# Reordering the opening of a graph layer: copies of turned exponentials ahead, the gram's addition last, transposes alternated, four clears moved

**Trace summary.** The page is one execution under the profiler, slowest core; times in us unless marked ns, Lnnn a source line. Parts: engine busy times, 40 slices in busy tenths (PEclk is TensorE's granted clock), DMA queues, the critical chain, the costliest instruction groups (busy, mean ns, idle before and its releaser), DMA issues. The chain is left out here.

```text
span 2201.4 us, 38923 instructions
## 1 busy us (share of the span) xinstructions
PE 1911.4 (87%) x10190; PEld 1576.4 (72%) x10190; DVE 1529.9 (69%) x3522; ACT 1310.0 (60%) x2336; POOL 1441.8 (65%) x989
## 2 busy tenths in 40 slices
PE   3687999999989988998999889998993587799988
PEld 2466788778877776877777778777783465688878
DVE  6654777777767766776777677677662467899955
ACT  2333776777667667765766577667662365456623
POOL 2111888888888888888888888888887460355500
PEclk9898999999999999999999999999996697899999
DMA  8656888988798889888987888888886953000012
GB/s 276 267 222 220 159 159 151 183 150 155 140 189 155 140 152 178 157 158 153 176 156 144 160 160 157 152 173 152 152 134 90 310 177 117 11 0 0 0 31 97
DMA packets 288967, 325.46 MB, mean 148 GB/s; under 512 B 30102, under 2 KB 251705, under 8 KB 288672
## 3 DMA queue, kind: packets, MB, share of 16 engines
q0 software_dynamic: 112896, 102.81, 37.8%
q1 hardware_dynamic: 170094, 216.13, 30.8%
q10 hardware_dynamic: 5746, 3.90, 0.7%
HBM read 167.64 MB, written 154.97 MB: 147 GB/s over the span
## 5 line engine op out<-in xcount | busy, mean ns | idle before, releaser
L903 POOL DMA_INDIRECT sums<-summed,out_idx x784 | 1239.9, 1582 | 293.5 <-issue 209.3
L957 PE MATMUL bank<-wf,hidT 128*128 128x256 f32 x3136 | 800.6, 383 | 0.0
L957 PEld LDWEIGHTS bank<-wf,hidT 128*128 128x128 f32 x3136 | 546.3, 192 | 54.6
L1048 ACT ACTIVATE hidT<-bank,bf 128x512 f32<-128x512 f32 x392 | 269.8, 688 | 257.3 <-PE bank L935 252.6
L1143 DVE TENSOR_TENSOR msg_low<-msg,msg_high 128x512 fp32r<-128x512 f32 x392 | 272.1, 694 | 180.4 <-ACT msg_high L1068 180.4
L1174 DVE TENSOR_TENSOR msg<-bank,gathered 128x512 f32<-128x512 f32 x392 | 269.3, 687 | 105.9 <-PE bank L957 99.0
L1068 ACT ACTIVATE msg_high<-msg 128x512 fp32r<-128x512 f32 x392 | 247.3, 631 | 93.1 <-DVE msg L1174 90.0
L955 PE MATMUL bank<-gnn_bf_halves,ones 128*128 128x256 f32 x784 | 297.9, 380 | 0.0
L1056 ACT ACTIVATE summed<-pair 128x516 f32<-128x516 f32 x392 | 230.4, 588 | 66.7 <-DMA sums<-summed,out_idx 65.2
L1075 ACT ACTIVATE gathered<-bank 128x512 f32<-128x512 f32 x392 | 231.9, 592 | 51.4 <-issue 28.0
L945 PE MATMUL bank<-window,spread 128*128 128x256 f32 x784 | 194.5, 330 | 67.6 <-DVE spread L1138 38.9
(11 more groups left out here) (333 smaller groups left out, 2806.1 us busy)
## 6 DMA issues: line engine op xcount, KB each, us to landing
window<-xn_halves SPq DMA_DIRECT2D x392, 128.0 KB
sums<-gate SPq DMA_DIRECT2D x32, 800.0 KB, 10.0
id_row<-id_rows SPq DMA_DIRECT2D x98, 256.0 KB, 4.9
attr<-attr_rows SPq DMA_DIRECT2D x98, 256.0 KB, 4.4
xn_halves<-xn_halves SPq DMA_DIRECT2D x7, 1792.0 KB, 6.6
id_row<-id_rows SPq DMA_DIRECT2D x98, 128.0 KB
sums<-summed,out_idx POOLq DMA_INDIRECT x784
res<-sums SPq DMA_DIRECT2D x24, 512.0 KB, 8.8
```

The lines of the kernel that those rows point to most:

```text
L903: nc.gpsimd.indirect_dma_start(g.sums_dram[k], bass.IndirectOffsetOnAxis(ap=out_idx[:, ET * c + t:ET * c + t + 1], axis=0), summed[c % 2][ ...
L957: mm = T.matmul(out, hidT[:, j // 2, f, ds((2 * (j % 2) + t) * P, P)], g.wf2[:, f, :], start=False, stop=f == CB - 1)
L1048: A.activation(hidT[:, h, f, :], hps[:], ACT.Silu, bias=g.bf1[:, f:f + 1]).then_inc(hid_ready, 1)
```

**Starting point.**

| what | value |
|---|---|
| median of 3 runs | 2204.8 us (2203.82 to 2208.07) |
| span of the profiled execution (the page gives no other time for it) | 2201.4 us |
| PE / DVE / ACT / POOL busy | 87% / 69% / 60% / 65% of the span |
| granted PE clock, mean | 0.952 of full speed |
| 100 to 120 us: PE busy, granted clock, DMA share | 16.12 us, 0.76, 0.75 |
| 160 to 180 us: PE busy, granted clock, DMA share | 19.55 us, 1.00, 0.92 |

**Task.**

```python
xn = _layernorm(x, axis=-1)
...
    k = jax.nn.softmax(k, axis=1)
    context = jnp.einsum('bnhd,bnhv->bhdv', k, v)
    out = jnp.einsum('bnhd,bhdv->bnhv', q, context).reshape(b, n, c)
...
    msg = x[col] * filt
    agg = jax.ops.segment_sum(msg, row, num_segments=x.shape[0])
```

**Patch.** In VectorE's list a group k used to run: add the gram of group k-2, statistics of k+2, normalise k+1, small preparations, copy the turned exponentials of k-1, maxima of k. It now runs: copy the exponentials of k-1, statistics of k+2, maxima of k, normalise k+1, small preparations, add the gram of k-1 (in the first group: normalise, statistics, maxima). TensorE alternates a quarter of `turn_x` with a quarter of `turn_e` instead of doing one after the other. Four of the 32 clearing transfers are issued right behind the loads of x, before the first store of halves. ScalarE runs a one-element exponential after each square root, on a small tile that VectorE sets to zero first.

```diff
+            early = len(pieces) // 8
+            for t, n in pieces[:early]:
+                clear(t, n)
+            pieces = pieces[early:]
...
-            def turn_x(k):
+            def turn_x(k, n):
...
-            def turn_e(k):
+            def turn_e(k, n):
...
             for k in range(NG):
-                turn_x(k)
+                for n in range(4):
+                    turn_x(k, n)
+                    if k:
+                        turn_e(k - 1, n)
                 if k == 0:
                     pe.wait_ge(weights_in, ALL_WEIGHTS)
-                if k:
-                    turn_e(k - 1)
                 k_product(k)
...
-            turn_e(NG - 1)
+            for n in range(4):
+                turn_e(NG - 1, n)
...
                 A.activation(here, here, ACT.Sqrt).then_inc(std_ready, 1)
+                A.activation(warm[:, k:k + 1], warm[:, NG:NG + 1], ACT.Exp)
...
+            act.wait_ge(cleared, CLEAR_WARM)
             root(0)
...
+            V.memset(warm[:], 0.0).then_inc(cleared, 1)
...
             for k in range(NG):
-                if k >= 2:
-                    add_group(k - 2)
+                if k:
+                    copy_e(k - 1)
+                else:
+                    normalise(1)
                 if k + 2 < NG:
                     row_stats(k + 2)
-                if k + 1 < NG:
+                maxima(k)
+                if k and k + 1 < NG:
                     normalise(k + 1)
...
                 if k:
-                    copy_e(k - 1)
-                maxima(k)
-            add_group(NG - 2)
+                    add_group(k - 1)
             copy_e(NG - 1)
```

More of the change, by code:

```diff
@@ L165, in opening @@
     var2 = sb("xn_var", [P, NT], F32)
+    warm = sb("warm", [1, NG + 1], F32)
     r2_rows = sb("r2_by_tile", [NT, P], F32)
@@ L201, in opening @@
     cleared, filled = sem("a_cleared"), sem("a_filled")
-    CLEAR_TAIL, CLEAR_WF1, CLEAR_BIAS, CLEAR_ONES, CLEAR_MASK, CLEAR_HEADS = 1, 2, 5, 6, 7, 11
+    CLEAR_WARM, CLEAR_TAIL, CLEAR_WF1, CLEAR_BIAS, CLEAR_ONES, CLEAR_MASK, CLEAR_HEADS = 1, 2, 3, 6, 7, 8, 12
     FILL_ZEROS, FILL_SQUARES, FILL_IDENT, FILL_COLS, FILL_SRC = 1, 3, 4, 7, 8
@@ L298, in _ @@
             T = nc.tensor
-            def turn_x(k):
[L302 to L310, removed]
+            def turn_x(k, n):
+                if n == 0:
+                    pe.wait_ge(xn_ready, (k + 1) * GT)
+                if 4 * k + n >= 2:
+                    pe.wait_ge(xT_ready, 4 * k + n - 1)
+                for i, t in enumerate(pair_tiles(n)):
+                    for b in range(CB):
+                        mm = T.transpose(turn[n % 2][:, ds((i * CB + b) * P, P)], x[:, k * GT + t, ds(b * P, P)],
+                                         g.ident[:])
+                mm.then_inc(turned, 1)
             def k_product(k):
@@ L322, in k_product @@
                     mm.then_inc(k_made, 1)
-            def turn_e(k):
[L326 to L333, removed]
+            def turn_e(k, n):
+                pe.wait_ge(k_exp, 4 * k + (2 if n == 0 else 4))
+                for i, t in enumerate(pair_tiles(n)):
+                    rows = rows_of(k * GT + t)
+                    for f in range(CB):
+                        mm = T.transpose(kps[n][0:rows, ds((i * CB + f) * P, P)], e_col[:, f, ds(t * P, rows)],
+                                         g.ident[:])
+                mm.then_inc(e_turned, 1)
             def gram_group(k):
```

**Predicted.** The opening was taken as bound by a chain around each seven-tile group, not an engine. Groups lose 27 to 31 us, the table saves 1 to 2, clears may cost 2 or 3: about 29 less, 2176 us, range 2168 to 2192.

**Outcome.** New time over old: 0.9843, so faster.

| | before | after |
|---|---|---|
| median of the runs compared | 2205.5 us | 2170.1 us (2165.8, 2170.1, 2172.3) |
| ratio | | 0.9843, 95% interval 0.9823 to 0.9863 |
| span of the profiled execution | 2201.4 us | 2164.0 us (its own time 2165.75 us) |
| first load of the message stage | 190.58 us | 151.67 us |
| first scatter of the message stage | 211.98 us | 173.82 us |

A fourth run of the changed kernel took 3773.72 us, for a reason that no trace shows, and is left out. The kernel is 1.6% faster. The opening alone ends 38.9 us earlier, and what follows takes as long as before: from the message stage's first load to the end 2010.8 us before, 2012.3 after.

What follows compares the result with a forecast made beforehand.

Steps and rivals of the forecast that it cites:

- The cause: In the opening's groups, the copy of the turned exponentials came behind statistics and normalisation; TensorE idled 8.50 us for it.
- The half clock: In the opening, TensorE starts at half clock after idling: first eight products 6.12 us, second eight 3.17.
- The clash of VectorE and GpSimd: In the opening's fourth group, seven normalisations take 5.93 us because GpSimd's subtraction runs beside them; the new order avoids it.
- The size: Third to fifth groups fall from 80.6 us to 50 to 54, so 27 to 31 go; later stages start about 29 earlier.
- the length of a group: In the opening, a group left with TensorE's own work takes 16.5 to 18 us; before, the fourth took 27.25.
- The small terms at the start: At the opening's start: warmed exponential table saves 1 to 2 us, early clears may cost 2 or 3.
- the early clears: At the opening's start, clears in front of the small identifier store that ScalarE awaits may cost 2 or 3 us.
- the warmed exponential table: In the opening's first group, having the exponential table warmed saves 1 to 2 us.
- The way in which it might have been slower: Stores and clears, squeezed into 30 us less, run short of DMA time; up to 2212 us, slower with chance 0.03.

**Why the prediction was right, and which of its steps missed.**

**The cause.** The main cause of the gain is that VectorE's list no longer holds the copy of the turned exponentials behind the statistics and the normalisation. Before, TensorE had made its transposes and then stood still for 9.63, 8.50 and 7.56 us in the third to fifth groups until that copy freed the banks and brought the data; after, it waited 0.81 us in all for it in the same three groups. The first and last of these waits before, then the three groups after:

```profile
76.45 6.06 PE L320 MATMUL bank<-xT,wqkv 128*128 128x448 f32 x8 [9.63 <-DVE e_node L488]
...
129.94 4.92 PE L320 MATMUL bank<-xT,wqkv 128*128 128x448 f32 x8 [7.56 <-DVE e_node L488]
```

```profile
79.43 3.24 PE L325 MATMUL bank<-xT,wqkv 128*128 128x448 f32 x8 [0.81 <-DVE e_node L496]
...
94.61 3.17 PE L325 MATMUL bank<-xT,wqkv 128*128 128x448 f32 x8
...
109.84 3.17 PE L325 MATMUL bank<-xT,wqkv 128*128 128x448 f32 x8
```

By the starts of GpSimd's subtraction, one in each group, these three groups took 34.1 us less, and the idle time accounts for 24.9 of them. With VectorE's order changed and nothing else, the opening ended 34.9 us earlier, of 38.9 with all parts; with the copy alone moved ahead, 28.8.

**The half clock.** The prediction had the first eight products at half clock after the wait, and at full clock without it. That held. Before, they took 6.06, 6.12 and 4.92 us, after 3.24, 3.17 and 3.17 us, with a granted clock of 0.76 (100 to 120 us) before and 1.00 after. This is 7.5 us more, so idle time and clock explain 32.4 of 34.1. Clearing away part of the wait did not bring the clock back: with GpSimd's subtraction put late and nothing else, the wait fell in two groups, to 4.91 and 3.98 us, and the first eight products still took 5.98 and 4.93.

**The clash of VectorE and GpSimd.** The prediction put the 5.93 us of the seven normalisations down to GpSimd's subtraction beside them. That was right. In the fourth group the subtraction ran from 95.91 to 99.87 us. The first of the seven normalisations, begun at 96.02, took 4.00 us, to just behind that end; the seven were done at 101.95, where alone they take 2.35 us in all. The Trainium skill, "SBUF — State Buffer", section "Who interferes with whom", describes an exclusive lock: "Whoever issues first gets the shared pair for the whole instruction; the other **fully blocks**". The trace agrees: one operation waited for GpSimd's end, and the six behind it kept their usual pace (1.93 us). The page says this of VectorE's two-port modes; in which mode the normalisation ran, no run here shows. But as a cause the clash is the smaller one: with the subtraction alone put behind the normalisation, the opening ended 8.6 us earlier. That run left a clash of the subtraction with a small preparation in the third group, so the whole would be about 12 us (an estimate). Nor did the change remove it. In the kernel after, a sum over 128x7 numbers ran into the subtraction of the third group instead:

```profile
65.25 3.97 POOL L298 TENSOR_TENSOR xn_halves<-x_rows_a,xn_halves 128x1792 fp32r<-128x1792 f32 x1 [11.27 <-ACT xn_halves L425]
...
66.33 2.91 DVE L135 TENSOR_TENSOR mom_tmp<-mom_raw 128x7 f32<-128x7 f32 x1
```

It takes 0.17 us elsewhere. It ended at 69.24, with the subtraction (69.22), and TensorE, at its products and gram until 75.44, never stood idle for it. The statistics just before it ran beside GpSimd and took the usual 2.38 us.

**The size.** The prediction set the gain at 29 us, and it was about 35 in time and 38.9 in the opening. The step that was mis-sized is the length of a group once it is TensorE's own work: 16.5 to 18 us by the shortest group before; it measured 15.1 to 16.2. The shortest group before still held transposes made one set after the other (about 4 us, alternated 3.1: 60.11 to 63.22), and products and gram were set at 12.5 us for 12.1. Three groups therefore gave 34.1 us, not 27 to 31. The stretch from the second group's subtraction to the third's gave 2.1 more, and the last group and the tail 2.5, for which the sum had no terms; the stretch from the first group's subtraction to the second's (1.9) made good the 1.6 us lost at the start.

**The small terms at the start.** Two came out otherwise: the early clears cost nothing that shows, and what the warmed exponential table saved was lost by a table load that came late. Early clears, issued ahead of the stores, were to hold up the small store of identifiers that ScalarE awaits, by 2 or 3 us. They do not: from that store's issue to the first copy took 5.72 us before (25.64 to 31.36), 5.75 with the early clears (27.22 to 32.97) and 5.69 with all clears late. The first copy came 1.6 us later for another reason, and 0.4 us of it is a later start of the statistics (15.10 to 15.50). The rest goes with the table load. Before, ScalarE loaded the square root's table at 16.77 us while the statistics ran:

```profile
16.77 1.28 ACT L404 ACT_TABLE_LOAD   x1 [16.77 <-issue]
```

The change puts a wait for the zeroed tile in front of the first square root and an exponential behind it, and the load now stands behind the statistics:

```profile
19.00 1.28 ACT L410 ACT_TABLE_LOAD   x1 [19.00 <-DVE mom_rstd L146]
...
20.53 0.20 DVE L481 RECIPROCAL mom_rstd<-mom_rstd 128x7 f32<-128x7 f32 x1 [1.09 <-ACT mom_rstd L410]
```

VectorE waits 1.09 us for the root. A kernel with both new orders but without that wait and those exponentials loaded the table at 16.95 us; whether the wait or the exponential moved the load was not tested apart. The warmed exponentials save the 1.28 us of a load ahead of the first exponentials (before, it ran from 42.65 to 43.93 with VectorE's maxima done). This saving and the late load nearly cancel: with VectorE's and TensorE's orders alone the opening ended only 0.4 us later than with the warmed table added.

**The way in which it might have been slower.** Transfers squeezed into less time were to hold up high halves and scatters. With all clears left behind the stores, the transfer engines were busy to 1.00 in one stretch, and the first scatter still moved along with the opening's end. So the full transfers cost nothing that shows here.

**What the named parts are worth.** "Adds the gram last" changes next to nothing by itself: read as one list, the addition at the end of one group stands where it stood before, at the start of the next, directly ahead of that group's copy; this is read from the lists and was not run by itself. The alternated transposes show no gain in time by themselves (ratio 1.0002, interval 0.9979 to 1.0025), as TensorE's waits for the copy grow by 0.5 to 0.6 us. The opening ended 2.8 us earlier in their one trace, and 2.5 us earlier when they were added to VectorE's order, of which 1.2 us lie in the groups; how much of this is theirs stays open. The early clears were worth about 1 us in one trace, less than the runs spread; whether that is theirs stays open.

**What to carry to other kernels.**

When an engine's list has work that another engine awaits and work that nobody awaits yet, put the awaited copy first; look for the row in which the bounding engine idles "until" a copy, and read what stood ahead of that copy in its engine's list. Price the wait with the clock that follows it: here 25 us of idle time cost another 7.5 us in slow products. For the length of a group after such a change, add up the bounding engine's own rows; the shortest group of the old order still held a wait of 0.65 us and the slower order of transposes.

**What the runs showed of the hardware.**

- A VectorE operation that clashed with GpSimd's subtraction waited for its end, however small it was: 2.91 us for a 128x7 sum that takes 0.17, 4.14 us for a 1x256 subtraction that takes 0.41. Row statistics (2.38 us for seven) took their usual time beside it.
- TensorE's first eight products took 5.98 us after an idle time of 4.91 us, hardly less than the 6.12 after 8.50, and 4.92 after 7.56: the slow start was not in proportion to the wait. With only VectorE's copy moved ahead, TensorE stood idle for 3.36 us ahead of a set of transposes, and the products behind them took 3.19 us, at full clock.
- A table load of ScalarE moved behind its neighbour's work (16.77 to 19.00 us) when a semaphore wait of the program was put ahead of the first function, and an exponential behind it; the two were not tested apart.
